# Two four-bit FFN stages of a seven-stage kernel: who makes the remainders, the product and the layer norm

## What was changed

In both four-bit stages VectorE multiplies silu by up straight from PSUM, in place of ScalarE's copy and GpSimd's product. The remainders of the transposed x and h are made by TensorE, which adds minus the rounded high part onto the transpose in PSUM; ScalarE then copies them out, in place of VectorE's subtractions. ScalarE applies the layer norm's scale and shift. VectorE's operations of tile g are interleaved with the rounding of tile g-1 and with the x of the next batch, the down product lags three tiles at another place of the step, and the layer norm is prepared two batches ahead. The block scale is kept negative, so one small operation of VectorE per tile falls away. The weights' preparation stays.

```diff
+            def normalise(b):
+                act.wait_ge(S["ln_shift"], b + 1)
+                act.wait_ge(S["xv"], TT * b)
+                for t in range(TT):
+                    last = nc.scalar.activation(F_.xn[:, t, :], x[:, b * TT + t, :], ACT.Identity,
+                                                bias=ln_shift[:, t:t + 1], scale=ln_rstd[:, t:t + 1])
+                last.then_inc(S["xn"], 1)
...
+            def xT_part(g, slot, part, ready, done):
+                act.wait_ge(S[ready], g + 1)
+                nc.scalar.activation(part[:, slot], F_.xT_ps.rearrange("p (k n) -> p k n", k=KD),
+                                     ACT.Copy).then_inc(S[done], 1)
...
+            def step(b, t, first, left):
+                g = TT * b + t
+                q = t % 2
+                if left or t < 3:
+                    xT_hi(g + 1, (t + 1) % TT)
+                if not (first and t < LAG4):
+                    hT_hi(g - LAG4, 1 - q)
+                act.wait_ge(S["g_ps"], g + 1)
+                if not (first and t < 2):
+                    act.wait_ge(S["mult"], g - 1)
+                nc.scalar.activation(F_.silu[:, q, :].rearrange("p (a n) -> p a n", a=2), F_.g_ps[:, 0:2, :],
+                                     ACT.Silu).then_inc(S["silu"], 1)
+                if not (first and t < LAG4):
+                    hT_lo(g - LAG4, 1 - q)
+                if left or t < 3:
+                    xT_lo(g + 1, (t + 1) % TT)
+                if not (first and t == 0):
+                    h_abs(g - 1, 1 - q)
+                if t == 1 and left:
+                    x_abs(b + 1)
+                if t == 3 and left >= 2:
+                    normalise(b + 2)
...
-            def step(b, t, first, final):
-                g = TT * b + t
-                act.wait_ge(S["g_ps"], g + 1)
-                if not (first and t < 2):
-                    act.wait_ge(S["mult"], g - 1)
-                nc.scalar.activation(F_.silu[:, t % 2, :].rearrange("p (a n) -> p a n", a=2), F_.g_ps[:, 0:2, :],
-                                     ACT.Silu).then_inc(S["silu"], 1)
-                act.wait_ge(S["u_ps"], g + 1)
-                if not (first and t < 2):
-                    act.wait_ge(S["hv"], g - 1)
-                nc.scalar.activation(F_.h[:, t % 2, :].rearrange("p (a n) -> p a n", a=2), F_.g_ps[:, 2:4, :],
-                                     ACT.Copy).then_inc(S["up"], 1)
-                if not (first and t < 2):
-                    hT_hi(g - 2, t % 2)
-                act.wait_ge(S["hq"], QSTEPS * g + 4)
-                nc.scalar.activation(F_.h_abs[:, t % 2, :], F_.h[:, t % 2, :], ACT.Abs,
-                                     scale=STEP).then_inc(S["h_abs"], 1)
-                if t == 1 and not final:
-                    x_abs(b + 1)
-                if not (final and t >= 2):
-                    xT_hi(g + 2, (t + 2) % TT)
...
             def hv(g, q, first=False):
-                pool.wait_ge(S["hq"], QSTEPS * (g + 1))
+                pool.wait_ge(S["hq"], g + 1)
                 if not first:
                     pool.wait_ge(S["hT_ps"], g - 1)
-                dequantise(nc.gpsimd, F_.hv[:, q, :], F_.h[:, q, :], F_.h_back[:, q, :]).then_inc(S["hv"], 1)
-            def step(b, t, first, final):
+                dequantise(nc.gpsimd, F_.hv[:, q, :], F_.h[:, q, :], F_.h_nscale[:, q, :]).then_inc(S["hv"], 1)
+            def step(b, t, first, left):
                 g = TT * b + t
-                q = t % 2
-                if t == 3 and not final:
-                    for slot in range(1, TT):
+                if t == 3 and left >= 2:
+                    ln_gpsimd(pool, S, b + 2)
+                if not (first and t == 0):
+                    hv(g - 1, 1 - t % 2, first and t < 3)
+                if t == 1 and left:
+                    for slot in range(TT):
                         xv(b + 1, slot)
-                pool.wait_ge(S["silu"], g + 1)
-                pool.wait_ge(S["up"], g + 1)
-                nc.gpsimd.tensor_tensor(F_.h[:, q, :], F_.silu[:, q, :], F_.h[:, q, :],
-                                        ALU.mult).then_inc(S["mult"], 1)
-                if t == 0 and not final:
-                    ln_gpsimd(pool, S, b + 1)
-                if t == 2 and not final:
-                    pool.wait_ge(S["xq"], QSTEPS * (b + 2))
-                    xv(b + 1, 0)
-                if not (first and t == 0):
-                    hv(g - 1, 1 - q, first and t < 3)
...
+            def nscale(out_, largest, sem):
+                nc.vector.tensor_scalar(out_, largest, -1.0 / 6.0, -1e-12, ALU.mult, ALU.min).then_inc(sem, 1)
+            def unit(v, inv, sem):
+                wide = inv.unsqueeze(2).to_broadcast([P, v.shape[1] // BLK, BLK])
+                nc.vector.scalar_tensor_tensor(blocks(v), blocks(v), -(1.0 - 2.0 ** -22), wide, ALU.mult,
+                                               ALU.mult).then_inc(sem, 1)
+            def round_(v, size, way, sem):
+                nc.vector.scalar_tensor_tensor(v, size, 1.5 * STEP, v, ALU.max, way).then_inc(sem, 1)
+            def shift(b):
+                dve.wait_ge(S["ln_rstd"], b + 1)
+                nc.vector.scalar_tensor_tensor(ln_shift[:, :], ln_mv[:, :, 0], -1.0, ln_rstd[:, :], ALU.mult, ALU.mult
+                                               ).then_inc(S["ln_shift"], 1)
...
-            def xT_lo(g, slot):
-                dve.wait_ge(S["xT_hi"], g + 1)
-                nc.vector.tensor_tensor(F_.xT_lo[:, slot], F_.xT_ps.rearrange("p (k n) -> p k n", k=KD),
-                                        F_.xT_hi[:, slot].bitcast(F32), ALU.subtract).then_inc(S["xT_lo"], 1)
-            def hT_lo(g, q):
-                dve.wait_ge(S["hT_hi"], g + 1)
-                nc.vector.tensor_tensor(F_.hT_lo[:, q, 0:4 * P], F_.hT_ps[:, 0:4 * P],
-                                        F_.hT_hi[:, q, 0:4 * P].bitcast(F32), ALU.subtract)
-                nc.vector.tensor_tensor(F_.hT_lo[0:96, q, 4 * P:6 * P], F_.hT_ps[0:96, 4 * P:6 * P],
-                                        F_.hT_hi[0:96, q, 4 * P:6 * P].bitcast(F32),
-                                        ALU.subtract).then_inc(S["hT_lo"], 1)
...
-            def step(b, t, first, final):
+            def step(b, t, first, left):
                 g = TT * b + t
-                if not final:
-                    if t == 0:
-                        ln_moments(dve, S, b + 1)
-                    if t == 2:
-                        round_x(b + 1)
                 q = t % 2
+                ahead = t == 3 and left >= 2
+                if ahead:
+                    ln_moments(dve, S, b + 2)
+                dve.wait_ge(S["silu"], g + 1)
+                dve.wait_ge(S["u_ps"], g + 1)
                 if not (first and t < 2):
-                    hT_lo(g - 2, q)
+                    dve.wait_ge(S["hv"], g - 1)
+                nc.vector.tensor_tensor(F_.h[:, q, :].rearrange("p (a n) -> p a n", a=2),
+                                        F_.silu[:, q, :].rearrange("p (a n) -> p a n", a=2), F_.g_ps[:, 2:4, :],
+                                        ALU.mult).then_inc(S["mult"], 1)
+                if not (first and t == 0):
+                    h_more(g - 1, 1 - q)
                 dve.wait_ge(S["mult"], g + 1)
-                quantise_scale(dve, S["hq"], QSTEPS * g, F_.h[:, q, :], F_.h_amax, F_.h_scale, F_.h_inv,
-                               F_.h_back[:, q, :])
-                if not (first and t < 3):
-                    add_y(g - 3)
-                if t == 0 and not final:
-                    normalise_x(b + 1)
-                if t == 1 and not final:
-                    scale_x(b + 1)
-                dve.wait_ge(S["h_abs"], g + 1)
-                quantise_round(dve, S["hq"], QSTEPS * g, F_.h[:, q, :], F_.h_abs[:, q, :])
-                if not (final and t >= 2):
-                    xT_lo(g + 2, (t + 2) % TT)
-            xT_lo(0, 0)
-            xT_lo(1, 1)
+                amax(F_.h_amax, F_.h[:, q, :], S["h_amax"])
+                if t == 0 and left:
+                    x_amax(b + 1)
+                if t == 1 and left:
+                    x_more(b + 1)
+                if ahead:
+                    shift(b + 2)
+                dve.wait_ge(S["h_amax"], g + 1)
+                nscale(F_.h_nscale[:, q, :], F_.h_amax, S["h_nscale"])
+                if not (first and t == 0):
+                    h_less(g - 1, 1 - q)
+                if t == 0 and left:
+                    x_nscale(b + 1)
+                dve.wait_ge(S["h_nscale"], g + 1)
+                nc.vector.reciprocal(F_.h_inv, F_.h_nscale[:, q, :]).then_inc(S["h_inv"], 1)
+                if not (first and t < LAG4):
+                    add_y(g - LAG4)
+                if t == 0 and left:
+                    x_inv(b + 1)
+                if t == 1 and left:
+                    x_less(b + 1)
+                dve.wait_ge(S["h_inv"], g + 1)
+                unit(F_.h[:, q, :], F_.h_inv, S["h_unit"])
```

(228 more changed lines are left out.)

22 lines of the change are left out of this document (10 added, 12 removed).

## The program it belongs to

```python
def fp4_quant_dequant(x):            # blocks of 16 along the last dimension
    xb = x.reshape(shape[:-1] + (shape[-1] // BLOCK, BLOCK))
    scale = jnp.max(jnp.abs(xb), axis=-1, keepdims=True) / 6.0
    scale = jnp.maximum(scale, jnp.float32(1e-12))
    xn = xb / scale
    idx = jnp.searchsorted(_MID, jnp.abs(xn))
    q = _GRID[idx] * jnp.sign(xn) * scale
    return q.reshape(shape)

def fp4_linear(x, w):
    return jnp.einsum('bsk,nk->bsn', fp4_quant_dequant(x), fp4_quant_dequant(w))

def _L1_ffn_ref(x, w_gate, w_up, w_down):      # H, I = 256, 704
    gate = fp4_linear(x, w_gate)
    y = fp4_linear(x, w_up)
    h = jax.nn.silu(gate) * y
    return fp4_linear(h, w_down)

x = L0_attn_emb                                # 8 x 512 x 256
x = x + 0.5 * _L0_ffn_ref(_layernorm(x, axis=-1), ...)
x = x + _L0_attn_ref(_layernorm(x, axis=-1), ...)
x = x + 0.5 * _L0_ffn_ref(_layernorm(x, axis=-1), ...)
x = x + 0.5 * _L1_ffn_ref(_layernorm(x, axis=-1), ...)   # four-bit stage
x = x + _L1_attn_ref(_layernorm(x, axis=-1), ...)
x = x + 0.5 * _L1_ffn_ref(_layernorm(x, axis=-1), ...)   # four-bit stage
```

## The kernel as it stood

| | |
|---|---|
| median of 3 runs | 3486.26 us (3484.07 to 3489.49) |
| profiled execution: its own time | 3483.53 us |
| its span in the profile | 3481.1 us |
| busy: PE, PE weight loads | 2957.8 us (85%), 2497.5 us (72%) |
| busy: VectorE (DVE), ScalarE (ACT), GpSimd (POOL) | 2433.8 us (70%), 1891.3 us (54%), 1391.4 us (40%) |
| granted TensorE clock, mean | 0.929 |
| last four-bit stage, first to last x transpose of a batch | from 3155.74 us to 3415.59 us |

### Profiler output for the unedited kernel

The page is one execution under the profiler, slowest core; times in us unless marked ns, Lnnn a source line. Parts: engine busy times, 40 slices in busy tenths (PEclk is TensorE's granted clock), DMA queues, the critical chain, the costliest instruction groups (busy, mean ns, idle before and its releaser), DMA issues. The chain is left out here.

```text
span 3481.1 us, 52516 instructions
## 1 busy us (share of the span) xinstructions
PE 2957.8 (85%) x17660; PEld 2497.5 (72%) x17660; DVE 2433.8 (70%) x4570; ACT 1891.3 (54%) x3930; POOL 1391.4 (40%) x1295
## 2 busy tenths in 40 slices
PE   7999968888888799994787676589999999996786
PEld 6889856666666589884677655467777777775776
DVE  6433467777777663347899756478888888887986
ACT  4444446666667444442333332278888888872332
POOL 3200422222221140023344356556676666663443
PEclk9999989999999899997899887789999999998898
DMA  5557300000000114641100245532222222201001
GB/s 171 194 190 273 117 19 1 1 0 0 0 0 0 58 55 174 243 155 49 51 0 0 55 175 192 207 106 72 67 73 68 70 68 73 68 22 51 0 0 49
DMA packets 120378, 275.50 MB, mean 79 GB/s; under 512 B 20086, under 2 KB 55926, under 8 KB 113270
## 3 DMA queue, kind: packets, MB, share of 16 engines
q1 hardware_dynamic: 108662, 177.74, 15.6%
q0 software_dynamic: 11520, 95.24, 7.4%
HBM read 182.35 MB, written 90.58 MB: 78 GB/s over the span
## 5 line engine op out<-in xcount | busy, mean ns | idle before, releaser
L143 PE MATMUL psum<-rounded 128*128 128x512 f32 (+3 forms) x1856 | 681.8, 367 | 80.3 <-DVE plain L1754 31.0
L144 PE MATMUL psum<-rounded 128*128 128x512 f32 (+3 forms) x1856 | 658.1, 355 | 0.0
L145 PE MATMUL psum<-rounded 128*128 128x512 f32 (+3 forms) x1856 | 656.3, 354 | 0.0
L1922 POOL TENSOR_TENSOR plain<-plain 128x512 f32<-128x512 f32 x512 | 517.2, 1042 | 248.7 <-DVE plain L1975 248.7
L143 PEld LDWEIGHTS psum<-rounded 128*128 128x128 f32 (+1 forms) x1856 | 375.9, 203 | 121.3 <-issue 40.0
L557 DVE TENSOR_TENSOR rounded<-plain,rounded 128x512 fp32r<-128x512 f32 x272 | 187.8, 691 | 381.4 <-ACT rounded L374 375.3
L1965 DVE TENSOR_REDUCE plain<-psum 128x1 f32<-128x512 f32 x512 | 351.7, 687 | 134.0 <-PE psum L2016 121.6
L1938 ACT ACTIVATE plain<-psum,plain 128x512 f32<-128x512 f32 x512 | 354.5, 692 | 164.7 <-DVE plain L1965 164.4
L145 PEld LDWEIGHTS psum<-rounded 128*128 128x128 f32 (+1 forms) x1856 | 372.7, 201 | 35.2
L144 PEld LDWEIGHTS psum<-rounded 128*128 128x128 f32 (+1 forms) x1856 | 375.5, 202 | 24.3
L1969 DVE TENSOR_TENSOR rounded<-psum,rounded 128x512 fp32r<-128x512 f32 x512 | 347.8, 679 | 6.3 <-ACT rounded L1944 5.7
(11 more groups left out here) (196 smaller groups left out, 6513.5 us busy)
## 6 DMA issues: line engine op xcount, KB each, us to landing
qk_d<-rounded SPq DMA_DIRECT2D x40, 1024.0 KB, 4.2
rounded<-qk_d SPq DMA_DIRECT2D x512, 64.0 KB, 2.0
rounded<-qk_d SPq DMA_DIRECT2D x128, 128.0 KB, 2.6
y_sorted<-plain SPq DMA_DIRECT2D x19, 512.0 KB, 3.9
plain<-x_sorted SPq DMA_DIRECT2D x18, 512.0 KB, 11.4
v_d<-rounded SPq DMA_DIRECT2D x8, 1024.0 KB, 3.9
rounded<-v_d SPq DMA_DIRECT2D x32, 256.0 KB, 3.3
plain<-in_L_ffn_w_dram SPq DMA_DIRECT2D x4, 1024.0 KB, 6.7
```

What stands on the lines that cost most here:

```text
L143: nc.tensor.matmul(out_, w_hi, v_hi, start=start, stop=False)
L144: nc.tensor.matmul(out_, w_hi, v_lo, start=False, stop=False)
L145: return nc.tensor.matmul(out_, w_lo, v_hi, start=False, stop=stop)
L1922: nc.gpsimd.tensor_tensor(pr, pr, A.r_sum[:, at:at + 1].to_broadcast([P, SEQ]), ALU.mult).then_inc(S["norm"], 1)
```

## On the chip

The edit saved 1.6% of the run time.

The kernel after takes 3431.10 us (median of 4 runs, 3428.84 to 3432.56) against 3487.42 us before: ratio 0.9839, 95% interval 0.9822 to 0.9856, 56.3 us less. The profiled execution took 3429.72 us, with a span of 3427.8 us.

What follows compares the result with a forecast made beforehand. VectorE was taken as nearly the bound, a serial loop the rest; batches falling to about 32 us save 37 us a stage, less perhaps 3 us for the drain, so 2 x 34 = 68 us: 3418 us, range 3390 to 3448 us.

Steps and rivals of the forecast that it cites:

- VectorE was nearly the bound: Repeating batches of the four-bit stage: VectorE busy 90.6%, 34.6 us of each 38.2 us batch.
- a serial loop the rest: Same batches: copy of up, GpSimd product (1.90 us a tile), block scale, magnitude, next silu take the time beyond VectorE's work.
- The two floors: Each batch after the change: VectorE's own work 31.1 us, TensorE's 31.0 us before any clock gain.
- 0.94 us estimated: VectorE's 704-element product from PSUM, scaled by proportion from 0.686 us for 512 elements; four add 3.8 us a batch.
- the sum: VectorE's work per batch: 34.6 us, less 7.3 us for remainders and normalisation, plus 3.8 us for products, leaving 31.1 us.
- TensorE was put at 31.0 us: TensorE's work per batch: 29.2 us plus 1.8 us for three added products a tile, less what a higher clock gives back.
- about 32 us a batch: Repeating batches after the change: some waits on top of the floors, 6.2 us less a batch, 37 us a stage.
- stays well below both: ScalarE's load in a batch was claimed to stay well below VectorE's and TensorE's; no size given.
- the forecast gain of 68 us: Both four-bit stages together: 2 x 34 us gained, giving 3418 us.
- a loss of 6 us: Around the repeating batches: first and last batches gain little, and the drain costs perhaps 3 us in each of two stages.
- The way to the other side: Four-bit stages: fixed orders keep loop time, TensorE's 0.45 us for 64 tiles adds 29 us: 3515 us; chance of slower 0.05.

## Looking back

### Why the prediction was right in direction and too high in gain

**The main cause of the gain.** Before, every tile ran through a loop over three engines (ScalarE's copy of up, GpSimd's product, VectorE's block scale, ScalarE's magnitude, then silu of the next tile), while VectorE was busy 34.7 us of each 38.2 us batch. The change opens the loop with two moves that need each other: VectorE takes the product from PSUM, and h is rounded one tile late. With the rounding put back into its own tile's step, all else as after, the kernel took 3519.3 us, 32 us more than before, and a batch 38.9 us in the mean of twelve against 33.6 us, though VectorE's work was only 28.1 us a batch. With the product put back on GpSimd it took 3528.0 us, a batch 40.8 us. The product's move alone, in the kernel before, gave 10.1 us, the remainders' move alone 22.3 us, and the whole change 56.3 us. With the new order but the remainders still on VectorE the kernel took 3459.8 us: VectorE had 34.1 us of work in a batch of 35.0 us (mean of twelve, from 33.0 to 37.2 us), so 27 us came with hardly less load than before, and the remainders' move gave the other 28.7 us.

**The bound before.** The prediction said that VectorE was nearly the bound and a serial loop the rest. That held: moving the remainders to TensorE alone gave 22.3 us, some 2 us a batch of the 6 us of subtractions removed; taking GpSimd's product out of the loop alone gave 10.1 us and left VectorE busy 94%. VectorE's work lay within 4 us of the whole batch, so the loop could not be removed alone with much gain.

**The two floors.** A floor is an engine's own work in a batch, which the batch cannot undercut. The prediction put VectorE at 31.1 us, and it measured 29.3 us. The product took 0.88 us against 0.94 us estimated. The small operation that makes the block scale, five of them a batch, fell from 409 to 199 ns on average, because fewer of them began while GpSimd was scaling back (the last section has the rows). A second small operation, 138 ns and also five a batch, fell away with the change; the sum had neither. TensorE was put at 31.0 us, before what a higher clock gives back; it was busy 31.1 us at a granted clock of 0.95, and 29.8 us at 1.00 in the kernel with the layer norm's moments a tile earlier.

**The step that failed.** The prediction took about 32 us a batch from the floors, with short waits on top, on the ground that ScalarE "stays well below both". The batches took 33.6 us. ScalarE was busy only 18.1 us of 34.07 us, but once a batch its position in the order stopped TensorE. The timeline of the kernel after, around one such place (start us, us, engine, line, idle before and releaser; L1277 is the magnitude, L1287 the end of a high part of h, L1635 the remainder made from it, L143 and L145 matmuls with the weights):

```profile
3260.97 0.79 ACT L1277 ACTIVATE plain<-plain 128x704 f32<-128x704 f32 x1 [0.55 <-DVE plain L1427]
...
3262.98 1.04 PE L1591 MATMUL psum<-ident,plain 128*128 128x128 f32 x8
3263.02 1.01 POOL L139 TENSOR_TENSOR ln_rstd<-ln_var,half_neg 128x4 f32<-128x4 f32 x1 [2.83 <-DVE ln_var L123]
...
3265.37 0.15 DVE L1435 SCALAR_TENSOR_TENSOR ln_shift<-ln_mv,ln_rstd 128x4 f32<-128x4 f32 x1
...
3265.61 0.32 PE L145 MATMUL psum<-rounded 128*128 128x352 f32 x1
3265.73 2.07 ACT L1267 ACTIVATE plain<-x,ln_shift,ln_rstd 128x256 f32 x4 [3.97 <-DVE ln_shift L1435]
...
3268.45 0.37 ACT L1287 ACTIVATE rounded<-psum 96x256 fp32r<-96x256 f32 x1
...
3268.87 0.50 PE L1635 MATMUL psum<-rounded 128*128 128x512 f32 x1 [2.94 <-ACT rounded L1287]
...
3269.47 0.49 PE L143 MATMUL psum<-rounded 128*128 128x352 f32 x1
```

The transposes (L1591) are done at 3264.02 us, and ScalarE is idle. But the layer norm for the batch after next comes first in its order and stands 3.97 us for VectorE's ln_shift. VectorE makes that only at 3265.37 us, behind the tile's product, a rounding and the maxima, though GpSimd's part of it was ready at 3264.03 us. The high part of h (ending with L1287) comes out only at 3268.82 us, TensorE stands 2.94 us, and its 352-column matmuls behind the stand last 0.49 us in the records where they lasted 0.32 us. The granted clock there (window, length, busy time of TensorE, its weight loads, VectorE, ScalarE and GpSimd, then the clock):

```profile
3269.40:3272.40 3.00, 3.00 (x12) 3.00 (x11) 0.00 (x0) 1.87 (x5) 0.00 (x0) 0.50 0.00 0
```

That is the lower of the two levels, 1.2 GHz instead of 2.4. The Trainium skill, page "PSUM — Partial Sum Buffer", section "Engine vs sequencer instructions", says that ScalarE's queue is strictly first in, first out; the trace agrees: from 3264.02 us on, copies whose transposes were done stood 1.71 us behind an idle ScalarE, and 2.0 us more behind the layer norm itself. With nothing changed but the moments (and GpSimd's part with them) taken one tile earlier and the shift at the head of the fourth tile's step, a batch of the last stage fell from 34.07 to 30.42 us and the kernel to 3391.4 us: TensorE's idle time in the batch fell from 2.94 to 0.60 us, and its busy time from 31.13 to 29.82 us as the granted clock rose from 0.95 to 1.00. So 39.7 us were left in that wait and the clock behind it, more than the 12 us by which the forecast gain of 68 us was too large. The estimate of 32 us asked for nothing that the engines could not do, since the batch without the wait takes 30.4 us. That the total missed by no more is partly luck: VectorE's floor was put 1.8 us too high, and the stretches around the twelve batches, put at a loss of 6 us, lost 1.4 us on balance.

**The way to the other side.** The prediction's worst case was that the fixed orders keep the engines in step, so that the loop's time stays and TensorE's added work comes on top, 3515 us. The change as made escaped it. The two kernels with one of its two moves undone, at 3519.3 and 3528.0 us, came near that figure, but only in part in that way: with the rounding put back a batch took 38.9 us, 0.7 us more than before, and with the product put back 40.8 us, and the rest of their loss lies at the starts and ends of the stages. That it is TensorE's added work that is paid there is not shown.

What is not shown: how much of the gain the layer norm's move to ScalarE brings by itself, as no run undid it alone; and what the late rounding would bring in the kernel before with nothing else changed.

### What to carry to other kernels

When the busiest engine is at 90% and a loop over several engines takes the rest, look for both limits before pricing either: here the product's move alone gave 10 us and the remainders' move alone 22 us, the whole change 56 us, and undoing either of the two moves that open the loop (the product on VectorE, the late rounding) cost all of it. An engine at half load can still be the bottleneck by its order: for each thing put into an engine's stream, ask what it waits for and what ready work stands behind it, and start its producers a step earlier. Here undoing one part at a time from the finished kernel showed this better than adding single parts to the old one.

### What the runs showed of the hardware

VectorE's multiplication with the broadcast block scale (L1427, 704 elements, two inputs in SBUF) took 0.88, 1.21 or 1.68 us, by what GpSimd did when it began. The timeline of the kernel after:

```profile
3254.13 0.88 DVE L1427 SCALAR_TENSOR_TENSOR plain<-plain 128x704 f32<-128x704 f32 x1
3254.28 3.60 POOL L1227 TENSOR_TENSOR plain<-plain 128x256 f32<-128x256 f32 x4 [1.16 <-DVE plain L1431]
...
3254.93 0.87 DVE L1517 TENSOR_TENSOR plain<-plain,psum 128x704 f32<-128x704 f32 x1
...
3258.80 1.39 POOL L1227 TENSOR_TENSOR plain<-plain 128x704 f32<-128x704 f32 x1 [0.92 <-DVE plain L1431]
...
3259.26 1.68 DVE L1427 SCALAR_TENSOR_TENSOR plain<-plain 128x704 f32<-128x704 f32 x1
```

The first began before GpSimd's and was not slowed. The second began 0.46 us into GpSimd's 1.39 us and ended at 3260.94 us; GpSimd's end at 3260.19 us plus 0.88 us would be 3261.07 us, so it ran almost wholly behind it. Those of 1.21 us began with 0.46 us of GpSimd's operation left. The Trainium skill, page "SBUF — State Buffer", section "Who interferes with whom", says that a VectorE instruction with two SBUF inputs contends with a GpSimd instruction that reads SBUF, and that issue order decides who blocks; the trace agrees, with 1.68 us against 0.88 us. The product from PSUM (L1517) has only one input in SBUF; begun 0.65 us into GpSimd's work it took 0.87 us, no longer than with GpSimd at rest (0.87 to 0.89 us).

A far smaller operation of VectorE is held up too, though it has one input: the one that makes the block scale from 44 maxima. In the kernel before:

```profile
3204.16 1.39 POOL L1227 TENSOR_TENSOR plain<-plain 128x704 f32<-128x704 f32 x1
...
3204.89 0.70 DVE L1207 TENSOR_SCALAR plain<-plain 128x44 f32<-128x44 f32 x1
```

It began 0.73 us into GpSimd's operation and ended at 3205.59 us, GpSimd's at 3205.55 us. In the kernel before with the product alone moved to VectorE, the same operation at the same place, with GpSimd at rest:

```profile
3237.43 0.18 DVE L1207 TENSOR_SCALAR plain<-plain 128x44 f32<-128x44 f32 x1
```

In the traces of these two kernels, of the kernel after, and of the kernel before with the remainders alone moved, all 146 such operations that began inside one of GpSimd's scalings back ended 0.04 to 0.05 us after it, and the 116 others took 0.17 to 0.19 us. So work on GpSimd can cost VectorE time in operations far smaller than GpSimd's own.
